# A small fill by GpSimd ahead of each indirect scatter and gather

**Profile.** One profiled execution on the slowest core, in us unless ns is written; L12 is line 12 of the kernel. 1 busy time (PEld: TensorE's weight loads), 2 busy tenths in 40 slices (PEclk: granted clock), 3 DMA queues, 4 the chain that ended last, 5 costly groups with the idle time before them and its releaser, 6 DMA issues.

```text
span 484.4 us, 5468 instructions
## 1 busy us (share of the span) xinstructions
PE 360.1 (74%) x1565; PEld 182.1 (38%) x1566; DVE 333.5 (69%) x772; ACT 233.2 (48%) x383; POOL 289.6 (60%) x203
## 2 busy tenths in 40 slices
PE   4998957959957968978185784636999868678693
PEld 3343312303403413424033552225565746344342
DVE  4798899999999999986325674422669854255341
ACT  2687855556556556443222672312887111246331
POOL 2142188899999999956741005785037565316755
PEclk9999977986887786899667998787799897599978
DMA  7114240585100100102113241111102021032201
GB/s 209 31 67 131 65 130 0 186 311 150 43 1 1 43 1 1 43 13 83 56 35 118 89 143 61 49 43 34 43 0 63 30 88 61 27 118 81 61 15 32
DMA packets 28811, 33.37 MB, mean 69 GB/s; under 512 B 5342, under 2 KB 20722, under 8 KB 28781
## 3 DMA queue, kind: packets, MB, share of 16 engines
q1 hardware_dynamic: 24268, 25.40, 17.1%
q0 software_dynamic: 3712, 6.84, 4.6%
q10 hardware_dynamic: 800, 0.78, 0.6%
HBM read 14.23 MB, written 19.65 MB: 70 GB/s over the span
## 4 chain that ended last, share of the span: by engine, by line
PE 30%; DVE 25%; issue 22%; ACT 10%; another core or an unknown queue 7%; DVEq 4%; POOL 1%; DMA 1%; ACTq 1%
DVE states L756 14%; PE ps L1804 3%; PE ps L1594 3%; PE ps L1583 2%; ACT scaled L1363 2%; PE ps L1315 2%; PE ps L1905 2%; DVE stats L978 2%; PE ps L153 1%; PE ps L1299 1%; PE ps L1306 1%; PE ps L1043 1%; PE ps L580 1%; ACT c_s L1821 1%
## 5 line engine op out<-in xcount | busy, mean ns | idle before, releaser
L894 POOL TENSOR_TENSOR states<-states,c_rows 128x1024 f32<-128x1024 f32 x60 | 142.6, 2413 | 14.9 <-DVE part L490 10.1
L756 DVE TENSOR_TENSOR_SCAN states<-ps,inp 128x1024 f32<-128x1024 f32 x64 | 140.5, 2263 | 0.4 <-ACT ps L750 0.3
L750 ACT ACTIVATE ps<-ps,bias_p,scale_p 128x1024 f32<-128x1024 f32 x64 | 75.0, 1177 | 56.5 <-PE ps L744 56.2
L1135 POOL DMA_INDIRECT slots<-x,put x56 | 54.6, 975 | 44.2 <-DVE put L1129 29.4
L744 PE MATMUL ps<-stack,sel 96*128 96x512 bf16 x128 | 46.9, 459 | 28.2 <-DVE states L756 28.2
L1259 POOL DMA_INDIRECT x<-answers,put x28 | 27.4, 978 | 46.7 <-DMA answers<-reply 38.7
L1458 POOL DMA_INDIRECT out<-reply,home x32 | 31.7, 991 | 25.5 <-DVE reply L1435 17.6
L1435 DVE SCALAR_TENSOR_TENSOR reply<-ps,rows,kept 128x128 f32<-128x128 f32 x64 | 18.5, 344 | 29.8 <-PE ps L1315 21.6
L778 PE MATMUL ps<-states,red 128*32 128x512 f32 x256 | 38.6, 711 | 0.2 <-POOL states L894 0.2
L744 PEld LDWEIGHTS ps<-stack,sel 96*128 96x128 bf16 x128 | 9.4, 104 | 66.3 <-DVE states L756 56.4
L1831 DVE SCALAR_TENSOR_TENSOR c_s<-c_u,c_w_tap,c_s 128x1024 f32<-128x1024 f32 (+1 forms) x20 | 20.6, 1067 | 12.2 <-ACT c_s L1821 11.8
(11 more groups left out here) (207 smaller groups left out, 673.9 us busy)
## 6 DMA issues: line engine op xcount, KB each, us to landing
slots<-zero SPq DMA_DIRECT2D x8, 528.0 KB
rows<-slots SPq DMA_DIRECT2D x16, 264.0 KB
steps<-part SPq DMA_DIRECT2D x4, 768.0 KB, 3.3
stack<-steps SPq DMA_DIRECT2D x12, 256.0 KB, 4.1
answers<-x SPq DMA_DIRECT2D x4, 512.0 KB, 3.2
answers<-reply SPq DMA_DIRECT2D x8, 256.0 KB, 3.0
x<-in_x SPq DMA_DIRECT2D x3, 512.0 KB, 6.2
out<-x SPq DMA_DIRECT2D x3, 512.0 KB
```

The lines of the kernel that those rows point to most:

```text
L750: act.activation(bank(ps, slot(b, u), 2), bank(ps, slot(b, u), 2), ACT.Exp, scale=m["scale_p"][:, group(u):group(u) + 1], bias=m["bias_p"] ...
L756: dve.tensor_tensor_scan(h[:, u * SEQ:(u + 1) * SEQ], bank(ps, slot(b, u), 2), inp[:, b * SEQ:(b + 1) * SEQ], 0.0, ALU.mult, ALU.add).then ...
L894: eng.tensor_tensor(h[:, u * SEQ:(u + 1) * SEQ], h[:, u * SEQ:(u + 1) * SEQ], c_rows[:, b * SEQ:(b + 1) * SEQ], ALU.mult).then_inc(done, 1)
L1135: pool.indirect_dma_start(out=m["slots"][n // BATCH], out_offset=bass.IndirectOffsetOnAxis(m["put"][:, b, i:i + 1], 0), in_=m["x"][:, b * ...
```

**Timings so far.**

| what | value |
|---|---|
| time, median of 3 runs (lowest to highest) | 481.85 us (479.62 to 482.43) |
| the profiled execution: its own time; span in the profile | 486.16 us; 484.4 us |
| mean granted TensorE clock | 0.854 of full speed |
| busy: PE, DVE, ACT, POOL | 360.1, 333.5, 233.2, 289.6 us |
| scatters of the first mixture, 28, begin and last start | 214.37 us, 255.46 us |
| gathers, 28 | 295.08 us to 332.91 us, with one bias addition among them |
| scatters of the second mixture, 28 | 370.59 to 381.05, 388.98 to 398.83, 402.41 to 412.20, 418.37 to 423.12 us |
| sends of replies, 32 | 433.05 us to 480.36 us |
| DMA queue of the indirect transfers | 3712 packets, 6.84 MB, 4.6% of 16 engines' span |
| DMA queues of instructions | 31 packets, 0.35 MB |

**Computes.**

```python
def _L0_ffn_ref(inputs, Wr, br, W1, b1, W2, b2):
    ...
    probs = jax.nn.softmax(logits, axis=-1)
    gate = jnp.max(probs, axis=-1, keepdims=True)
    idx = jnp.argmax(probs, axis=-1)
    mask = jax.nn.one_hot(idx, E, dtype=jnp.float32)
    pos = (jnp.cumsum(mask, axis=0) * mask).astype(jnp.int32)
    mask = mask * (pos < C).astype(jnp.float32)
    ...
    expert_in = jnp.einsum('nd,nec->ecd', x, dispatch)
    h = jax.nn.relu(jnp.einsum('ecd,edf->ecf', expert_in, W1) + b1[:, None, :])
    eo = jnp.einsum('ecf,efd->ecd', h, W2) + b2[:, None, :]
    out = jnp.einsum('ecd,nec->nd', eo, combine)
    ...
x = x + _L0_attn_a_ref(_layernorm(x, axis=-1), ...)
x = x + _L0_ffn_ref(_layernorm(x, axis=-1), ...)
x = x + _L0_attn_b_ref(_layernorm(x, axis=-1), ...)
x = x + _L0_ffn_ref(_layernorm(x, axis=-1), ...)
```

**Change tried.** Ahead of each scatter and each gather, GpSimd writes zeros to a buffer of 128 x 352 bf16 that nothing reads. Each fill waits for the one before it by a semaphore of its own. There are 84 fills: 56 ahead of scatters and 28 ahead of gathers. The sends of replies have none.

```diff
+def pause(pool, m):
+
+    k = next(m["pauses"])
+    need(pool, m["paused"], k)
+    pool.memset(m["pause"][:, :], 0.0).then_inc(m["paused"], 1)
...
+            ("pause", [P, 352], BF16),
...
+    m["paused"], m["pauses"] = plan.sem("gpsimd", "paused"), itertools.count()
...
         need(pool, self.placed, n + 1)
         for i in self.sent_tiles(n):
+            pause(pool, m)
             pool.indirect_dma_start(out=m["slots"][n // BATCH], out_offset=bass.IndirectOffsetOnAxis(m["put"][:, b, i:i + 1], 0),
...
         for i in range(h * HT, (h + 1) * HT):
+            pause(pool, m)
             pool.indirect_dma_start(out=m["x"][:, b * BT + i, 0:D], out_offset=None, in_=m["answers"],
```

More of the change, by code:

```diff
@@ L11 @@
+import itertools
 from contextlib import ExitStack
@@ L924, in router_memory @@
             ("total", [P, BT], F32), ("cum", [P, BT, EXPERTS], F32), ("pos", [P, BT], F32), ("offset", [P, BT], F32),
-            ("hot", [P, BT, EXPERTS], F32), ("pick", [EXPERTS, EXPERTS, P], BF16), ("minus", [P, 1], F32), ("put", [P, BATCH, BT], I32), ("row_logit", [P, BATCH, BT * EXPERTS], F32)):
+            ("hot", [P, BT, EXPERTS], F32), ("pick", [EXPERTS, EXPERTS, P], BF16), ("minus", [P, 1], F32), ("put", [P, BATCH, BT], I32), ("pause", [P, 352], BF16), ("row_logit", [P, BATCH, BT * EXPERTS], F32)):
         m[name] = plan.sb(name, shape, dt)
```

**Effect.** Run time went down by 1.6%.

| | before | after |
|---|---|---|
| time, median of 10 runs each (lowest to highest) | 483.69 us (479.62 to 492.05) | 474.88 us (473.94 to 476.61) |
| ratio, 95% interval | | 0.984 (0.980 to 0.988) |
| profiled execution: its own time; span | 486.16; 484.4 us | 477.34; 475.5 us |
| first gather to first scatter of the second mixture | 75.5 us | 67.3 us |
| from there to the first send | 62.5 us | 60.4 us |

The kernel is faster, by some 1.6%. In the two profiled executions nearly all of the gain (8.2 of 8.9 us of the spans' difference) lies between the first gather and the next mixture's first scatter. Its runs lie within 2.7 us of each other; those of the kernel before lie 12.4 us apart. A ratio leaves out runs over 1.5% above the fastest of the same kernel; where the kernel before spreads so widely, this makes a ratio somewhat smaller a gain than the medians show.

A forecast was written before the change was run, and what follows sets the result against it. The prediction took idle stretches on the chain, read as starvation by back-to-back indirect transfers, as recoverable time: 481.85 + 4 (direct price) - 12 (relief) = about 474 us, 80% between 461 and 489 us.

The forecast's parts named there:

- The stated gain: Whole kernel: 4 us of price against 12 us of recovered waits, taking 481.85 us to about 474 us.
- The likeliest case: Whole kernel faster by over 1%, chance 0.47; within 1% had 0.20 and slower by over 1% had 0.33.
- The fill's own length: Ahead of GpSimd's transfers: a fill takes some 0.39 us, partly hidden in the gap, lengthening a period by about 0.27 us.
- Most of that has slack: GpSimd's streams: of 23 us added over 84 transfers, most would not lengthen the kernel.
- four scatters alone: Last four scatters, first at 418.37 us: VectorE's 9.88 us wait for rows read back grows by 1.1 us.
- the direct price of 4 us: Scatters, gathers and the product between scatters: 1.1 us at the last scatters, an estimated 3 us more elsewhere, about +4 us.
- The relief: Streams of gathers and scatters: spacing lets starved work through, returning about two thirds of 15.4 us plus 2 us, 12 us.
- Two idle stretches: On the chain, 8.78 us from 317.31 during gathers and 6.65 us from 407.13 during scatters, with no releasing engine named.
- lesser ones: Smaller idle stretches, of which 2 us were expected to come back.
- That the sends keep their waits: At the sends, which get no fills, the waits were expected to remain; no size given.
- The way to the slower side: Idle stretches last until a stream ends whatever its spacing, so longer streams lengthen them: 487 us; no separate chance given.

The follow-up runs named there:

- a second one: The changed kernel run again, unedited, beside the kernel before: 473.62 us (12 runs) against 477.25 us, ratio 0.994 (0.991 to 0.997).

**Why the prediction was right.**

**The main cause.** In the kernel before, GpSimd issues indirect transfers with 0.30 us between them, and meanwhile updates of semaphores that TensorE raises reach their waiters up to 8.9 us after the modelled end of its work (half of all matched updates take no more than some 12 ns). With a fill of 0.41 us ahead of each, 0.57 us lie between transfers, and no such update in the gathers or in the second mixture's scatters is over 0.25 us late. ScalarE's copy of the transposed v, for one, began 8.2 us after the transposes had ended, and with the fills it begins while they still run. With fills ahead of the gathers alone, lateness remained at the scatters (5.0 us); with fills ahead of the scatters alone, it remained at the gathers (7.9 us). With fills of 8 elements, which leave the spacing at 0.30 us, it stayed (7.05 us) and so did the time (ratio 0.999); with fills as long as those of the change, but on one partition, it was gone and the kernel ran at 0.988 of the kernel before. So it is time between transfers that relieves, neither the instruction nor what it writes. The clock granted to TensorE is not the cause: between the first gather and the second mixture's first scatter it was 0.82 of full speed in the trace of the kernel before, which took 75.5 us there, and 0.80 in a second trace of the changed kernel, which took 67.3 us.

**The direction and the time.** 474 us was predicted, with 461 to 489 us as the range, and 474.88 us measured. The stated gain, 7.9 us from 481.85, compares with 8.8 us between the medians of that comparison, but with 3.6 us in a second one, where the kernel before ran at 477.25 us. The likeliest case, faster by over 1%, was met in the first (ratio 0.984), but not in the second (0.994). The closeness to 1 us is partly luck: the kernel before is itself uncertain by more.

**The fill's own length: right.** A fill of 0.39 us and a period longer by 0.27 us were worked out from two other fills; 0.408 us and 0.28 us (1.26 to 1.54) were measured. Only what does not fit into the gap that is there anyway lengthens the period: fills of 0.12 us left it at 1.27 us.

**"Most of that has slack": wrong, and the failed step of the sum.** Of the 23 us by which 84 fills lengthen the streams, the prediction let 4 us count. In it VectorE's wait for the last rows read back was to grow by 1.1 us, for four scatters alone. It grew by 3.8 us, from 9.88 to 13.69. As the two traces read, the slack between batches of scatters had been made in part by the very lateness that the change removes: with VectorE on time, three batches of scatters follow one another without a pause, from 382.96 to 413.76 us, and 20 fills stand in that row, not four (by estimate 20 x 0.28 = 5.6 us). Before, these batches began 13.4 and 16.0 us apart (388.98, 402.41, 418.37 us); after, 12.3 us apart each, which is just eight periods of 1.54 us. Likewise VectorE's waits for gathers rose from 2.5 to 10.0 us. In these traces the direct price of 4 us was thus too small, as it was taken from the old schedule; what it came to in the whole time was not measured apart from the relief.

**The relief: right in that a spaced stream lets it through, but loosely named and too small.** Two idle stretches, 15.4 us together, were read as starvation of something that shares a path with the indirect transfers, and 12 us of gain were set on them and lesser ones. What came late is now known: news of TensorE's finished work; whether it shares a path is not. And there was more of it: waits put down to remote or to issue of 13.3, 8.8 and 6.7 us on VectorE alone fell away, and two further stretches on the same chain of the kernel before had not been counted:

```profile
326.12 8.90 another core or an unknown queue
...
393.97 4.32 another core or an unknown queue
```

Relief and price were both undercounted in these two traces, and the errors cancelled in the sum. What the lateness costs also varies from one execution to the next. From the first gather to the second mixture's first scatter, the traces of the kernels without full fills ahead of the gathers took 75.5 us (before), 69.2 us (fills ahead of scatters alone) and 69.8 us (fills of 8 elements), and those of the five kernels with them 66.4 to 67.3 us. The trace on which the prediction rests, of an execution of 486.16 us, shows the highest cost of the three.

**That the sends keep their waits: right.** Seven late updates remained there, up to 6.95 us. Fills ahead of the sends as well removed all of them and brought VectorE's last addition 11.0 us forward, yet the time was 475.60 us, beside 474.88 and 473.62 us without them, since the sends themselves then ended last.

**The way to the slower side**, a hold that lasts to the end of a stream whatever its spacing, did not occur: 0.57 us between transfers was enough. It had some ground, though: of the eight late updates of the kernel before in gathers and the second mixture's scatters, four came 1.6 to 2.2 us after the last transfer of a row had ended.

**What is left open.** Lateness was looked for in one traced execution of each kernel, two of the changed one, and of the other runs only the times are known. Open are also these: whether a transfer every 1.54 us would also relieve if the 0.57 us lay elsewhere in it; how short a gap would do, between 0.30 and 0.57 us; why it is TensorE, above all, whose updates are held; and how the gain splits between gathers and scatters, where the times of the two kernels with one part each are too uncertain (478.36 us from 4 runs, 476.62 us from 10, beside 478.61 us).

**What to carry to other kernels.**

Where a wait on TensorE is put down to "remote" or to nobody, though the kernel has one core, compare the end of the matmul with the start of its reader, and look at what GpSimd is issuing meanwhile. If it is a row of indirect transfers, some time between them can be worth more than it costs, and it need only be time: here a fill of 0.4 us on one partition did, and full fills gained 1.6% and 0.6% in two comparisons. Price it against the schedule that the relief will make, not the one in the old trace, for the stream that is stretched may become what the others wait for.

**What the runs showed of the hardware that was not expected.**

- TensorE's semaphores came up to 8.9 us late during back-to-back indirect transfers by GpSimd, against a median of some 12 ns over all matched updates. VectorE's was late too, but only once in each of the three kernels without full fills ahead of the first mixture's scatters, by 1.6 to 2.2 us, during these. The DMA engines were no more than 24% busy in the stretches of the kernel before in which these updates were late (16% from 312 to 324 us, 18% to 335, 17% from 389 to 398.8 and 24% from 402 to 412.2 us), which speaks against a lack of their bandwidth.
- Kernels that have late updates in every stream spread over 8 to 14 us (before 12.4, 13.9 and 7.8 us; fills of 8 elements 14.2 us), the changed kernel over 2.7 and 4.3 us, and the kernel with none at all over 0.8 us. This suggests that what the lateness costs is a matter of chance from run to run; it is not shown, as one execution of each kernel was traced, and two of the changed one.
- A fill's time hardly depends on its partitions, but on its elements: 352 elements took 408 ns on 128 partitions and 383 ns on one, and 8 elements on 128 partitions took 122 ns.
